# A four-stage image block on eight cores: whole-length steps in the first selective scan, with three smaller moves beside it

### What does this kernel compute?

```python
x = x + L0(_gn(x))                       # attention, 6 heads, 1024 tokens
x = x + L1(_gn(x))                       # selective scan, 4 directions x 192 channels x 16 states
x = x + L2(_gn(x))                       # conv and top-30 mask
x = x + L3(_gn(x))                       # mixer

# L1, for each direction k, channel d, state n, along l = 1024 tokens:
dA = jnp.exp(dtt[..., None] * A)                         # "decay"
h = h * dA + (dtt * ut)[..., None] * bt[:, :, None, :]   # "state", input = dtu * B
y = jnp.einsum('bkdn,bkn->bkd', h, ct)                   # product with C, summed over n

# L3: in_proj -> z, xBC, dt; conv + silu; chunked scan over 8 chunks of 128 tokens
def step(carry, inp):
    st, dec = inp
    new = carry * dec[:, :, None, None] + st             # the state after the last chunk is not used
    return (new, carry)
y = (y - mu) / jnp.sqrt(var + EPS) * norm_w + norm_b
y = y * z
out = y @ out_proj_w.T
```

### What does the change do?

In the first scan a step is no longer cut. The decay of the odd step of a pair overwrites the dt block in SBUF, which no other step needs by then; the decays of the even steps all go to one pair of PSUM banks. A dt block is therefore reloaded only after the scan of its odd step, and the ring of dt blocks grows from two to three, paid for by one of the eight step buffers. Products by GpSimd become one in three (it was one in four) in the first scan and one in four (it was one in six) in the second. In the mixer all of z is projected before the chunk loop, the state after the last chunk is not worked out, and the normalisation of the first half ends after the loop.

```diff
-        DTR, DUR, NBUF, LEAD = 2, 3, 8, 3
-        MORE = 3
+        DTR, DUR, NBUF, LEAD = 3, 3, 7, 3
+        MORE_DT, MORE = 2, 3
...
         step = area([NBUF, L])
+        dt_third = area([L])
...
-        def from_psum(i, last):
-            return i % 6 > 0 if last else i % 4 > 0
+        def vector_product(i, last):
+            return i % 4 > 0 if last else i % 3 > 0
+
+        def decay_in_psum(i, last):
+            return last or STEPS[i][5] == 0
...
-        def decay_place(i, p, last):
-            d = cuts(last) * i + p
-            return (ps[2], ps[1], ps[0])[d % PLACES][:, :] if last else bank((4, 5, 3)[d % PLACES])
+        def decay_place(i, last):
+            if last:
+                return (ps[2], ps[1], ps[0])[i % PLACES][:, :]
+            return ps[2][:, :] if decay_in_psum(i, last) else dt_slots[i // 2 % DTR]
...
+                if i % 2 and not last and i - 1 + 2 * dt_ring < NSTEP:
+                    sp.wait_ge(m_h, i + 1)
+                    spread_dt(sp, b, i - 1 + 2 * dt_ring, i // 2 % dt_ring, m_dtl[i // 2 % dt_ring])
                 if i % 2 == 0:
-                    if i + 2 * dt_ring < NSTEP:
-                        sp.wait_ge(m_da, cuts(last) * (i + 2))
+                    if last and i + 2 * dt_ring < NSTEP:
+                        sp.wait_ge(m_da, i + 2)
                         spread_dt(sp, b, i + 2 * dt_ring, i // 2 % dt_ring, m_dtl[i // 2 % dt_ring])
...
+                before = i - (PLACES if last else 2)
+                if before >= 0 and decay_in_psum(i, last):
+                    if vector_product(before, last):
+                        act.wait_ge(m_hcv, products_by_vector(before, last))
                     else:
-                        act.wait_ge(m_h, cuts(last) * before + q + 1)
+                        act.wait_ge(m_h, before + 1)
                 at = 24 * k + 2 * j + f
-                nc.scalar.activation(decay_place(i, p, last), dt_slots[i // 2 % dt_ring][:, cols], ACT.Exp,
+                nc.scalar.activation(decay_place(i, last), dt_slots[i // 2 % dt_ring], ACT.Exp,
                                      scale=v_na[:, at:at + 1]).then_inc(m_da, 1)
...
+            def scan(i):
+                way = order_of(STEPS[i][1])
+                rate, own = decay_place(i, last), step[:, i % NBUF, :]
+                dve.wait_ge(m_bu, i + 1)
+                dve.wait_ge(m_da, i + 1)
+                h = rate if vector_product(i, last) and decay_in_psum(i, last) else own
+                nc.vector.tensor_tensor_scan(h[:, way], rate[:, way], own[:, way], 0.0,
                                              ALU.mult, ALU.add).then_inc(m_h, 1)
...
             for i in range(NSTEP):
                 next(front)
                 scan(i)
                 next(front)
-                if last:
-                    if i >= 1:
-                        product(i - 1)
-                else:
-                    scan(i, 1)
-                    product(i, 0)
-                    product(i, 1)
+                if last or i % 2 == 0:
+                    product(i - 1)
+                if not last and i % 2 == 0:
+                    product(i)
...
-        PROJ = (0, 3, 1, 2, 4)
-        PROJ_PS = (0, 1, 3, 0, 1)
+        PROJ = (0, 3, 1, 2, 4, 5, 6)
+        PROJ_PS = (0, 1, 3, 0, 1, 0, 0)
...
+            project(5)
             pe.wait_ge(b_da, 7)
...
             conv_bc(range(AHEAD, 6)).then_inc(b_cp, 1)
+            project(6)
...
-                pe.wait_ge(b_xw, c + 1)
-                pe.wait_ge(b_bt, c + 1)
-                pe.wait_ge(b_ec, c + 1)
-                nc.tensor.matmul(ps[3][0:32, HALF:HALF + DI], BT[:, c % 2, :], XW[:, c % 2, :],
-                                 start=True, stop=True).then_inc(b_y, 1)
-                if c < NCH // 2:
-
-                    if c >= 1:
-                        pe.wait_ge(b_zhc, c)
-                    for k, m in enumerate(CT):
-                        mm = nc.tensor.matmul(ps[1][:, HALF:L], w_z[0:m, k, 128 * (1 + c // 2):128 * (2 + c // 2)],
-                                              XN[0:m, k, half(c % 2)], start=(k == 0), stop=(k == 1))
-                    mm.then_inc(b_zh, 1)
+                if c + 1 < NCH:
+                    pe.wait_ge(b_xw, c + 1)
+                    pe.wait_ge(b_bt, c + 1)
+                    pe.wait_ge(b_ec, c + 1)
+                    nc.tensor.matmul(ps[3][0:32, HALF:HALF + DI], BT[:, c % 2, :], XW[:, c % 2, :],
+                                     start=True, stop=True).then_inc(b_y, 1)
...
             norm_sum(1, Y[:, :, half(1)], b_yc, NCH, b_mu)
-            out_proj(0)
+            out_proj(0, (0, 1))
             norm_sum(1, SQ, b_sq, 2, b_va)
-            out_proj(1)
+            out_proj(0, (2,))
+            out_proj(1, (0, 1, 2))
...
-                if c == NCH // 2 + 2:
-                    finish(0)
+            finish(0, range(0, 3))
             centre(1)
+            finish(0, range(3, 4))
             added(0)
-            finish(1)
+            finish(1, range(4))
             added(1)
```

More of the change, by code:

```diff
@@ L344, in build @@
         early = area([4, L])
-        dtr = area([DTR, L])
+        dtr = area([DTR - 1, L])
         dur = area([DUR, L])
@@ L384, in build @@
         used[0] = at_front
-        more_dt = area([MORE, L])
+        more_dt = area([MORE_DT, L])
         more_du = area([MORE, L])
-        dt_slots = [dtr[:, i, :] for i in range(DTR)] + [more_dt[:, i, :] for i in range(MORE)]
+        dt_slots = [dtr[:, 0, :], dtr[:, 1, :], dt_third] + [more_dt[:, i, :] for i in range(MORE_DT)]
         du_slots = [dur[:, i, :] for i in range(DUR)] + [more_du[:, i, :] for i in range(MORE)]
@@ L1127, in build @@
         m_cb = [None] + [sem(f"scan_c_block_loaded_{k}") for k in range(1, K)]
-        m_dtl = [sem(f"scan_dt_block_loaded_{i}") for i in range(DTR + MORE)]
+        m_dtl = [sem(f"scan_dt_block_loaded_{i}") for i in range(DTR + MORE_DT)]
         m_dul = [sem(f"scan_dtu_block_loaded_{i}") for i in range(DUR + MORE)]
@@ L1150, in rings @@
         def rings(last):
-            return (DTR + MORE, DUR + MORE) if last else (DTR, DUR)
+            return (DTR + MORE_DT, DUR + MORE) if last else (DTR, DUR)
         def block_loads(m, ring):
@@ L1168, in build @@
         GROUP_END = [max(i for i, st in enumerate(STEPS) if st[0] == g) for g in range(4)]
-        def from_psum(i, last):
-            return i % 6 > 0 if last else i % 4 > 0
[L1176 to L1186, removed]
+        def vector_product(i, last):
+            return i % 4 > 0 if last else i % 3 > 0
+        def decay_in_psum(i, last):
+            return last or STEPS[i][5] == 0
         def products_by_vector(i, last):
-            return sum(from_psum(j, last) for j in range(i + 1))
+            return sum(vector_product(j, last) for j in range(i + 1))
         def products_by_pool(i, last):
@@ L1200, in wait_products, with order_of @@
             if products_by_vector(i, last):
-                eng.wait_ge(m_hcv, cuts(last) * products_by_vector(i, last))
+                eng.wait_ge(m_hcv, products_by_vector(i, last))
         PLACES = 3
-        def decay_place(i, p, last):
-            d = cuts(last) * i + p
-            return (ps[2], ps[1], ps[0])[d % PLACES][:, :] if last else bank((4, 5, 3)[d % PLACES])
-        def local(k, last):
-            n = L // cuts(last)
-            return slice(0, n) if k < 2 else slice(n - 1, None, -1)
+        def decay_place(i, last):
+            if last:
+                return (ps[2], ps[1], ps[0])[i % PLACES][:, :]
+            return ps[2][:, :] if decay_in_psum(i, last) else dt_slots[i // 2 % DTR]
+        def order_of(k):
+            return slice(0, L) if k < 2 else slice(L - 1, None, -1)
         def keep_clock(n, at):
@@ L1307, in scan_sp @@
                     for q in range(2, max(dt_ring, du_ring)):
+                        if q < du_ring:
+                            spread_du(sp, b, 2 * q, q, m_dul[q])
+                        if q == 2:
+                            sp.wait_ge(m_wd, 112 * (b + 1))
                         if q < dt_ring:
                             spread_dt(sp, b, 2 * q, q, m_dtl[q])
-                        if q < du_ring:
-                            spread_du(sp, b, 2 * q, q, m_dul[q])
                 if i == (0 if last else 5):
@@ L1349, in scan_sp @@
             sp.wait_ge(m_bu, NSTEP)
-            sp.wait_ge(m_da, cuts(last) * NSTEP)
+            sp.wait_ge(m_da, NSTEP)
             wait_products(sp, NSTEP - 1, last)
@@ L1355, in scan_act, with decay @@
             dt_ring, _ = rings(last)
-            pieces_all = cuts(last) * NSTEP
-            def decay(d):
-                if d >= pieces_all:
+            def decay(i):
+                if i >= NSTEP:
                     return
-                i, p = d // cuts(last), d % cuts(last)
                 _, k, j, _, _, f = STEPS[i]
-                if d == 0:
+                if i == 0:
                     act.wait_ge(p_dt, 32 * b + 32)
```

(108 more changed lines are left out.)

### What did one profiled run look like?

One profiled execution on the slowest core, in us unless ns is written; L12 is line 12 of the kernel. 1 busy time (PEld: TensorE's weight loads), 2 busy tenths in 40 slices (PEclk: granted clock), 3 DMA queues, 4 the chain that ended last, 5 costly groups with the idle time before them and its releaser, 6 DMA issues. The chain is left out here.

```text
span 1437.7 us, 11570 instructions; the slowest of 8 cores (1417.3 to 1437.7 us)
## 1 busy us (share of the span) xinstructions
PE 1071.3 (75%) x3603; PEld 341.1 (24%) x3603; DVE 1118.8 (78%) x1226; ACT 528.8 (37%) x746; POOL 705.6 (49%) x364
## 2 busy tenths in 40 slices
PE   5999999648998896887656697465555656666796
PEld 2332223111221121221223352011111111322451
DVE  2667673568988799998978654899999997878563
ACT  1235453435655463556002331333333333103330
POOL 1000000167886897875206430998888883007420
PEclk9889999769999998798778698799899989778798
DMA  5000001699658765745400000998797640000000
GB/s 159 1 0 12 12 12 34 173 260 228 170 144 199 187 166 144 204 129 152 165 1 0 1 1 5 243 242 207 182 236 181 165 124 1 0 1 0 1 1 22
DMA packets 45964, 149.71 MB, mean 104 GB/s; under 512 B 9104, under 2 KB 9104, under 8 KB 45776
## 3 DMA queue, kind: packets, MB, share of 16 engines
q1 hardware_dynamic: 40816, 145.96, 39.8%
q10 hardware_dynamic: 5088, 3.02, 1.0%
HBM read 128.93 MB, written 18.40 MB: 102 GB/s over the span
## 5 line engine op out<-in xcount | busy, mean ns | idle before, releaser
L1530 POOL TENSOR_TENSOR arena<-arena 128x1024 f32<-128x1024 f32 x192 | 446.2, 2353 | 93.1 <-POOLq L2212 48.3
L1236 PE MATMUL ps<-arena,later_pack 128*32 128x512 f32 x768 | 352.9, 641 | 150.4 <-DVE arena L1460 96.6
L1446 DVE TENSOR_TENSOR_SCAN ps<-ps,arena 128x512 f32<-128x512 f32 (+1 forms) x224 | 361.8, 1621 | 28.0 <-ACT ps L1376 20.2
L1376 ACT ACTIVATE ps<-arena,later_pack 128x512 f32<-128x512 f32 (+1 forms) x288 | 235.2, 834 | 348.4 <-DVE arena L1460 286.8
L1460 DVE TENSOR_TENSOR arena<-ps,arena 128x512 f32<-128x512 f32 (+1 forms) x224 | 187.2, 863 | 0.0
L1040 DVE TENSOR_REDUCE arena<-ps 128x1 bf16<-128x512 f32 x192 | 124.2, 687 | 61.8 <-PE ps L748 61.2
L1236 PEld LDWEIGHTS ps<-arena,later_pack 128*32 128x32 f32 x768 | 70.3, 114 | 426.6 <-issue 391.7
L788 PE MATMUL ps<-arena 64*128 64x512 f32 x384 | 115.1, 645 | 36.3 <-ACT arena L977 20.7
L977 ACT ACTIVATE arena<-ps 128x512 f32<-128x512 f32 x192 | 103.9, 594 | 92.4 <-PE ps L788 81.8
L1546 POOL TENSOR_TENSOR arena<-arena 128x1024 f32<-128x1024 f32 x40 | 94.1, 2352 | 67.2 <-DVE arena L1446 65.2
L1446 DVE TENSOR_TENSOR_SCAN arena<-ps,arena 128x512 f32<-128x512 f32 (+1 forms) x64 | 96.3, 1504 | 20.9 <-POOL arena L1530 16.3
(11 more groups left out here) (192 smaller groups left out, 1270.7 us busy)
## 6 DMA issues: line engine op xcount, KB each, us to landing
arena<-scan_dt SPq DMA_DIRECT2D x96, 512.0 KB, 5.2
arena<-scan_dtu SPq DMA_DIRECT2D x96, 512.0 KB, 7.0
arena<-scan_bc SPq DMA_DIRECT2D x32, 512.0 KB, 9.8
scan_dt<-arena SPq DMA_DIRECT2D x8, 512.0 KB, 10.8
scan_dtu<-arena SPq DMA_DIRECT2D x8, 512.0 KB, 10.5
scan_dt<-arena SPq DMA_DIRECT2D x8, 256.0 KB, 9.8
scan_dtu<-arena SPq DMA_DIRECT2D x8, 256.0 KB, 10.6
XN<-arena SPq DMA_DIRECT2D x24, 64.0 KB, 2.2
```

The costliest lines, as they stand in the source:

```text
L1236: mm = nc.tensor.matmul(ps[3][32 * q:32 * q + 32, HALF * h:HALF * h + HALF], sel_y[:, r, :], step[:, i % NBUF, HALF * h:HALF * h + HALF], ...
L1376: nc.scalar.activation(decay_place(i, p, last), dt_slots[i // 2 % dt_ring][:, cols], ACT.Exp, scale=v_na[:, at:at + 1]).then_inc(m_da, 1)
L1446: nc.vector.tensor_tensor_scan(h, rate[:, way], h_in[:, o], first if p else 0.0, ALU.mult, ALU.add).then_inc(m_h, 1)
L1530: pool.tensor_tensor(step[:, i % NBUF, :], du_slots[i // 2 % du_ring], Bb[2 * (k // 2) + f], ALU.mult).then_inc(m_bu, 1)
```

### How fast was the old version?

| what | us |
|---|---|
| median of 3 runs (lowest, highest) | 1449.86 (1438.68, 1476.13) |
| the profiled execution, its own time | 1439.51 |
| its span on the slowest core (core 7) | 1437.7 |
| spans of the 8 cores | 1417.3 to 1437.7 |

### What happened to the run time?

Run time went up by 3.5%.

The changed kernel takes 1493.3 us (median of four runs, 1491.36 to 1493.76), against 1444.41 us before: 3.5% slower, ratio 1.035 with a 95% interval of 1.0292 to 1.0408.

A forecast was written before the change was run, and what follows sets the result against it. VectorE was taken to bound both scans. Gains of 18 us in the first scan, 9 in the second and 20 in two mixers, 47 off about 1442, gave 1395; it predicted 1397 us, between 1374 and 1424.

The forecast's parts named there:

- the duration of a whole scan: First scan: 96 whole scans at 2279 ns and 64 products at 1199 ns, 219 and 77 us, relieving VectorE of some 36 us.
- what bounds the stage: First scan: VectorE holds it, 85 to 95% busy; GpSimd holds 301 us for the scan alone, TensorE has about 50 us slack.
- the mechanism of whole steps: First scan: whole scans and products replace half ones and relieve VectorE, 18 us gained of the stage's 373.
- the second scan: Second scan: eight products of 1199 ns leave VectorE, 9 us gained; VectorE remains the limit.
- the mixers: Mixer: gate's matmuls moved ahead give 6 us, the last chunk's state matmul and wait 4; 10 per image, 20 for two.
- The strongest way to end slower: First scan: ScalarE waits for the only PSUM pair, VectorE behind it; fuller GpSimd, lower clock; about 1475 us; slower by over 2% 0.03.

### Why was the prediction wrong?

**The main cause.** In the new first scan 48 scans and 32 products of VectorE read both their inputs from SBUF, and in the traces such an instruction and a GpSimd operation on SBUF take turns: a GpSimd operation that takes 2.35 us alone took 4.33 when a scan of this kind ran in between. The scans took 3924 ns in the mean instead of 2279 and GpSimd's multiplications 3126 and 3477 instead of 2354. The stage, from the first to the last scan instruction, grew from 366 to 434 us on the slowest core. With one factor of these scans read from PSUM (a constant in place of the decay) and every wait left in place, the kernel took 0.988 of the time before; with one factor of the odd products too, 0.968, where the change itself took 1.035.

**The step that failed: the duration of a whole scan.** The prediction took 2279 ns for all 96 scans and 1199 ns for all 64 products. The rows of the kernel before that it took them from are of instructions with one input in PSUM (`ps,arena`). The change puts the decay of every odd step into SBUF, so those rows did not apply to half of the steps. In the sum, 48 scans cost 1.64 us more each on VectorE, 79 us, and 128 GpSimd operations together 110 us more ((3126 - 2354) x 96 + (3477 - 2354) x 32, in ns). VectorE was forecast to be relieved of 36 us.

**A second step failed with it: what bounds the stage.** The prediction set VectorE's load against GpSimd's 301 us as two loads that run side by side. In the changed kernel GpSimd's 128 operations took 409 us in all, in a stage of 434, and VectorE waited 54.9 us for the inputs that they make. An estimate of what the two need of SBUF in turn is 128 x 2.354 = 301 us for GpSimd, 48 x 2.28 = 109 us for the odd scans and 32 x 1.20 = 38 us for the odd products, 449 us. It lies a little above the 434, as the full durations are too much: one scan held GpSimd up by 1.98 us and one product by 1.05. The same sum with GpSimd's share put back to one product in four is 120 x 2.354 + 109 + 48 x 1.20 = 449 us again, and with that one edit the kernel took 1498 us, no less than the 1493 of the change.

**The warning stood in the trace of the kernel before.** In the second mixer VectorE's convolution taps have both tensors in SBUF. Two of them alone take 2.61 us; beside GpSimd's part of the convolution five take 9.63. The timeline of the kernel before (start us, us, what):

```profile
1298.54 2.61 DVE L2018 SCALAR_TENSOR_TENSOR arena<-arena,later_pack 128x1024 f32<-128x1024 f32 x2
...
1312.86 9.63 DVE L2018 SCALAR_TENSOR_TENSOR arena<-arena,later_pack 128x1024 f32<-128x1024 f32 x5
...
1314.80 2.38 POOL L2034 TENSOR_TENSOR arena<-arena 128x640 f32<-128x640 f32 x1
```

Single instructions of this one line and one shape, 1.28 us at 1299.86 and 2.45 us at 1320.04, were the sign, though it was not tried apart there. The half scans of the kernel before, all with an input in PSUM, lie between 1161 and 1297 ns.

**Right: the mechanism of whole steps, once the inputs are not both in SBUF.** The prediction counted 18 us gained in the stage. With one factor of the odd scans and odd products read from PSUM the stage took 332 to 338.5 us on the eight cores where it had taken 355 to 366, in the mean 26 us less, so this term was put too low. The whole kernel took 1394 us, where the kernel with the first scan of before and all else changed took 1418. That 1394 lies beside the forecast is in part luck: the stage gave 8 us more than forecast, and in the traced execution the core that ended last took 239.9 us after its last scan, where six others took 225 to 228, so its gain in that mixer was gone. (The prediction's parts add up to 1395; for the 2 us between that and its 1397 it gives no reason.) So the one PSUM place for the even decays, the later reload of the dt block and the seven buffers did not stand in the way of the gain. That kernel reads a constant in place of the odd decays and odd states, so it shows what the order is worth, not a way to have it.

**Right: the second scan.** Forecast 9 us for eight products moved to GpSimd, measured 8 (300.4 to 292.4 us).

**Right in sum on most cores, not in its parts: the mixers.** The forecast was 10 us for each image, 6 from moving the gate's matmuls out of the chunk loop and 4 from the end; measured on the slowest core were 9 in the second image. The chunk loop gave 3.4 and not 6 (from 57.0 to 53.6 us between its first and last product with the scores), since VectorE's product came onto the chain once the gate's matmuls were gone; the tail gave 7.3 and not 4 (from 33.7 to 26.4 us, from the last such product to the last addition), since neither the last state's matmul nor the work of the first half stood between the last two chunks; which of the two gave how much was not tried. The work between the scan and the chunk loop, into which the gate's matmuls moved, took 1.5 us longer (from 140.5 to 142.0).

In the first image the slowest core of the changed kernel lost its gain again: 246.4 us between the two scans where seven of the cores before took 240 to 242, with a granted clock of 0.64 in 877 to 907 us, where the other cores had 0.84 to 1.00. It was not this core alone. With the mixers and the second scan changed and the first scan left as it was, seven cores took 230 us there and the slowest took 245.6, at a granted clock of 0.73 in 810 to 850 us where the others had 1.00. The kernel took 1418 us, 21 less than before, where the second scan and two mixers had been counted at 29. In four of the five traced executions with these mixers one core or more lost the gain in one of them; in the kernel with GpSimd's share put back to one product in four none did. In the traced execution of the kernel before, the times between the scans lay within 5 us of each other on the eight cores. The prediction had such a loss only in its way to end slower. What starts the stretch of low clock was not tried.

**The strongest way to end slower was named wrongly.** The prediction named VectorE waiting for ScalarE, which itself waits for the one PSUM place of the even decays. In the changed kernel the scans waited for ScalarE 1.7 us in all in the first scan, and for GpSimd's inputs 54.9 us.

### What carries over to other kernels?

Before an operand of a VectorE instruction moves from PSUM to SBUF, look at what GpSimd does at that time. If the instruction then has both inputs in SBUF and GpSimd works on SBUF, add the two durations instead of overlapping them, and take a duration only from a row with the same kinds of operands. In the traces here the sign was one shape on one line with a mean well above its shortest, on both engines at once (3924 ns against 2281, and 3126 against 2354); busy shares near 100% hide it, as the waiting is counted as busy.

### What did the runs show that was not expected?

VectorE can lose many turns in a row. In the changed kernel one scan took 13.62 us, at the same place on each of the eight cores, and GpSimd, whose operations followed each other without a gap, kept the way to SBUF through five of them. The timeline of the slowest core:

```profile
559.06 2.35 POOL L1515 TENSOR_TENSOR arena<-arena 128x1024 f32<-128x1024 f32 x1
559.14 13.62 DVE L1435 TENSOR_TENSOR_SCAN arena<-arena 128x1024 f32<-128x1024 f32 x1
...
561.37 2.34 POOL L1531 TENSOR_TENSOR arena<-arena 128x1024 f32<-128x1024 f32 x1
563.68 6.93 POOL L1515 TENSOR_TENSOR arena<-arena 128x1024 f32<-128x1024 f32 x3
```

The five end at 570.61 us and the scan at 572.76, 2.15 us later. ScalarE, which could not write the next decay before, waited 12.56 us behind it. A second scan took 9.13 us; most of the 48, beside a busy GpSimd, took 3.1 to 4.5. What decides between the two was not tried.
